# A graph-attention layer on one core: loops over row blocks written out, and the opening rearranged

## The diff under test

TensorE, ScalarE, VectorE and SyncE get their eight row blocks as straight code, with constants in place of the register values that their waits compared with (and a wait on a constant no longer adds to the counter `passed`). The maximum of f2 is taken by a transpose on TensorE, a maximum on VectorE, and a matmul that spreads it over the partitions, instead of by GpSimd. The four sums of h over a quarter of the columns (`quarter`) go from the opening into the first row block, after the third step of each of its first four chunks. VectorE weights two of the first chunk's eight blocks of 128 columns ahead of the first step and the other six after it; GpSimd weights all chunks of the second kind one after another, the first among them, ahead of its loads for the second row block. On ScalarE the exponential of z and the squares go behind signs, and x is loaded ahead of W and a. The new semaphores and the one-element tile `top` are left out here.

```diff
...
-            eng.wait_ge(signal, value).then_inc(passed[eng], 1)
+            if isinstance(value, int):
+                eng.wait_ge(signal, value)
+            else:
+                eng.wait_ge(signal, value).then_inc(passed[eng], 1)
...
-        def over_supers(eng, one):
-
-            one(0, True, False)
-            with eng.Fori(1, S - 1) as s:
-                one(s, False, False)
-            one(S - 1, False, True)
-
-        def weigh(e, link, kind, c):
-
-            blocks = slice(B * c, B * c + B)
-            w = q[:, kind, blocks].rearrange("p (t o) -> p t o", o=1).to_broadcast([P, B, F1])
+        def over_supers(one):
+
+            for s in range(S):
+                one(s, s == 0, s == S - 1)
+
+        def weigh(e, link, kind, t0, t1):
+
+            blocks = slice(t0, t1)
+            wide = sums[:, kind, 0:t1 - t0]
+            w = q[:, kind, blocks].rearrange("p (t o) -> p t o", o=1).to_broadcast([P, t1 - t0, F1])
...
             if e is nc.gpsimd:
-                e.tensor_tensor(wide[:, kind], h[:, blocks], w, ALU.mult)
+                e.tensor_tensor(wide, h[:, blocks], w, ALU.mult)
...
             else:
-                link(e.tensor_tensor(wide[:, kind], h[:, blocks], w, ALU.mult))
-                link(e.tensor_copy(high, wide[:, kind]))
-            return e.tensor_tensor(low, wide[:, kind], high, ALU.subtract)
+                link(e.tensor_tensor(wide, h[:, blocks], w, ALU.mult))
+                link(e.tensor_copy(high, wide))
+            return e.tensor_tensor(low, wide, high, ALU.subtract)
...
+            sp.dma_start(x_all.rearrange("p g e f -> p g (e f)"), x.rearrange("(g p e) f -> p g (e f)", p=P, e=HALF)) \
+                .then_inc(x_loaded, 16)
...
                 sp.dma_start(a_in[:, :], a.rearrange("(c f) o -> f (c o)", c=2)).then_inc(a_loaded, 16)
-            sp.dma_start(x_all.rearrange("p g e f -> p g (e f)"), x.rearrange("(g p e) f -> p g (e f)", p=P, e=HALF)) \
-                .then_inc(x_loaded, 16)
-            rows_in(0)
-            with sp.Fori(1, S) as s:
+            for s in range(S):
...
             own = [2]
-            pool.wait_ge(stat_ready, 1)
-            nc.gpsimd.partition_all_reduce(fmax[:, 0:1], stat[:], P, RMAX).then_inc(fmax_ready, 1)
...
+            for c in range(CH):
+                if c:
+                    pool.wait_ge(parts_ready[1], c)
+                weigh(nc.gpsimd, link, 1, B * c, B * c + B).then_inc(parts_ready[1], 1)
+
...
                 for c in range(CH):
-                    if s == 0 and c + 1 < CH:
-                        pool.wait_ge(parts_ready[1], c + 1)
-                        weigh(nc.gpsimd, link, 1, c + 1).then_inc(parts_ready[1], 1)
...
             nc.scalar.activation(q[:, 1], f12[:, :, 1], ACT.Exp, bias=fmax[:, 2:3], scale=SLOPE).then_inc(q_ready, 1)
-            act.wait_ge(z_ready, 1)
-            nc.scalar.activation(ab[:, :, :, 0], z[:], ACT.Exp).then_inc(ab_ready, 1)
...
                 for c in range(CH):
+                    for i in range(D):
+                        d = c * D + i
+                        if d == 0 and not first:
+                            hold(act, f1row_taken, s * 2)
+                        if d == 2 and not first:
+                            take_low(s - 1)
+                        sign(s, side, d)
+                        if d == 0 and not last:
+                            next_f1(s)
+                        if d == 1 and first:
+                            act.wait_ge(z_ready, 1)
+                            nc.scalar.activation(ab[:, :, :, 0], z[:], ACT.Exp).then_inc(ab_ready, 1)
...
                                              accum_out=squares[:, c:c + 1]).then_inc(squares_ready, 1)
-                    for i in range(D):
-                        d = c * D + i
-                        if d == 0:
-                            if not first:
-                                hold(act, f1row_taken, s * 2)
-                            if not last:
-                                next_f1(s)
-                        if d == 2 and not first:
-                            take_low(s - 1)
-                        sign(s, side, d)
...
-            one(0, 0, True, False)
-            with act.Fori(0, S // 2 - 1) as u:
-                one(u * 2 + 1, 1, False, False)
-                one(u * 2 + 2, 0, False, False)
-            one(S - 1, 1, False, True)
+            for s in range(S):
+                one(s, s % 2, s == 0, s == S - 1)
...
             for product in take_products(dve, "dve", copy):
-                if product in (("h", 6), ("h", 10)):
-                    quarter(product[1] // 4 - 1)
...
                     dve.wait_ge(f12c_ready, 1)
+                    dve.wait_ge(stat_turned, 1)
+                    nc.vector.reduce_max(top[:], f1wide[0:1, 1, 0:P], AX_X).then_inc(top_ready, 1)
...
                     nc.vector.tensor_scalar(bound[:, 1:2], bound[:, 1:2], -1.0, None, ALU.mult).then_inc(bound_ready, 1)
-            quarter(2)
-            dve.wait_ge(fmax_ready, 1)
-            nc.vector.tensor_scalar(fmax[:, 1:2], fmax[:, 0:1], -1.0, None, ALU.mult)
-            nc.vector.tensor_scalar(fmax[:, 2:3], fmax[:, 0:1], -SLOPE, None, ALU.mult).then_inc(shift_ready, 1)
+            dve.wait_ge(top_spread, 1)
+            copy(fmax[:, 0:1], f1wide[:, 1, P:P + 1]).then_inc(top_taken, 1)
+            nc.vector.tensor_scalar(fmax[:, 1:2], f1wide[:, 1, P:P + 1], -1.0, None, ALU.mult).then_inc(top_taken, 1)
+            nc.vector.tensor_scalar(fmax[:, 2:3], f1wide[:, 1, P:P + 1], -SLOPE, None, ALU.mult).then_inc(top_taken, 1)
+            dve.wait_ge(top_taken, 3).then_inc(shift_ready, 1)
...
             nc.vector.tensor_scalar(z[:, 0], z[:, 0], 0.0, None, ALU.min).then_inc(z_ready, 1)
-            quarter(3)
...
             dve.wait_ge(product_made, len(products))
-            for kind in range(2):
-                weigh(nc.vector, link, kind, 0).then_inc(parts_ready[kind], 1)
+            weigh(nc.vector, link, 0, 0, 2).then_inc(parts_ready[0], 1)
...
                         with_sign(s, d)
-                        look(s, c, i)
-                        without_sign(s, d)
+                        if d == 0 and first:
+                            without_sign(s, d)
+                            dve.wait_ge(parts_ready[0], 1)
+                            weigh(nc.vector, link, 0, 2, B).then_inc(parts_ready[0], 1)
+                            look(s, c, i)
+                        else:
+                            look(s, c, i)
+                            without_sign(s, d)
                         if i == 1 and first and c + 1 < CH:
-                            dve.wait_ge(parts_ready[0], c + 1)
-                            weigh(nc.vector, link, 0, c + 1).then_inc(parts_ready[0], 1)
+                            dve.wait_ge(parts_ready[0], c + 2)
+                            weigh(nc.vector, link, 0, B * c + B, B * c + 2 * B).then_inc(parts_ready[0], 1)
+                        if i == 2 and first and c < 4:
+                            quarter(c)
...
                         reciprocal(s - 1)
-            over_supers(dve, one)
+            over_supers(one)
...
                     pe.wait_ge(f12c_ready, 1)
+                    if g == 0:
+                        pe.wait_ge(stat_ready, 1)
+                        nc.tensor.transpose(f1wide[0:1, 1, 0:P], stat[:], ident[:]).then_inc(stat_turned, 1)
+                    else:
+                        pe.wait_ge(top_ready, 1)
+                        nc.tensor.matmul(f1wide[:, 1, P:P + 1], top[:].to_broadcast([1, P]), ident[0:1, 0:1],
+                                         start=True, stop=True).then_inc(top_spread, 1)
...
             turn(0, 0)
+            pe.wait_ge(top_taken, 3)
...
                     if d % D == 0:
-                        for kind in range(2):
-                            pe.wait_ge(parts_ready[kind], d // D + 1)
+                        pe.wait_ge(parts_ready[0], d // D + min(d, 1) + 1)
+                        pe.wait_ge(parts_ready[1], d // D + 1)
+                    if d == 1:
+                        pe.wait_ge(parts_ready[0], 2)
...
-            with pe.Fori(0, S - 1) as s:
-                super_block(s, False)
-            super_block(S - 1, True)
+            for s in range(S):
+                super_block(s, s == S - 1)
...
```

More of the change, by code:

```diff
@@ L83, in gat_layer @@
         stat = sb("stat", [P, 1], F32)
+        top = sb("top", [1, 1], F32)
         bound = sb("bound", [P, 5], F32)
@@ L117, in gat_layer @@
         z = sb("z", [P, 2, NB], F32)
-        wide = sums
         alone, recip, mean, var, rstd, work = (tiny[:, i] for i in range(6))
@@ L128, in gat_layer @@
         product_taken = {"dve": sem("product_taken_dve"), "act": sem("product_taken_act")}
-        stat_ready, fmax_ready, shift_ready = sem("stat_ready"), sem("fmax_ready"), sem("shift_ready")
+        stat_ready, stat_turned, top_ready = sem("stat_ready"), sem("stat_turned"), sem("top_ready")
```

(1 more changed line is left out.)

## The program it belongs to

```python
h = x @ W
f1 = h @ a1
f2 = h @ a2
e = leaky_relu(f1[:, None] + f2[None, :], 0.01)
e = where(adj > 0, e, -1e12)
attention = softmax(e, axis=1)
h_prime = attention @ h
return layernorm(x + elu(h_prime))     # each row, eps 1e-5
```

## Baseline

| | |
|---|---|
| time, median of 3 runs | 731.92 us (731.53 to 733.56) |
| the profiled execution's own time | 730.87 us |
| its span, first to last instruction | 728.7 us |
| busy, TensorE / VectorE / ScalarE / GpSimd | 630.5 / 605.4 / 568.8 / 236.5 us |
| share of the last chain, TensorE / VectorE / "issue" | 74% / 12% / 9% |
| first matmul of the row blocks, end of the last | 38.90 us, 705.71 us |
| instruction queue q8 | 100 packets, 1.64 MB |
| adj loads: first and last issue | 9.2 us, 627.7 us |
| adj loads: issue to landing, min / median / max | 8.2 / 37.1 / 72.4 us |

### One profiled run, no edit

How to read it: one execution, slowest core, us unless ns; L and a number is a source line. 1 busy time by engine, 2 the same in 40 slices (tenths; PEclk the granted TensorE clock), 3 DMA queues, 4 the chain that set the end, 5 groups by cost and what they waited for, 6 DMA issues and landing times.

```text
span 728.7 us, 26078 instructions
## 1 busy us (share of the span) xinstructions
PE 630.5 (87%) x10467; PEld 624.3 (86%) x10467; DVE 605.4 (83%) x1031; ACT 568.8 (78%) x596; POOL 236.5 (32%) x322
## 2 busy tenths in 40 slices
PE   4488888699978999699988999699996999899970
PEld 4488787699978999699988999699996999899970
DVE  2899996589985999689984999579994899888986
ACT  2497786779967999679967899679967999699920
POOL 5153542423334234423234234422244233321110
PEclk9889999899998999999998999899998999999995
DMA  8999999999999999999999999999999999993000
GB/s 169 105 107 106 107 108 107 108 108 108 107 128 108 107 108 123 112 108 108 107 128 107 108 108 111 123 107 108 108 127 108 107 107 108 127 106 35 2 31 16
DMA packets 74418, 75.20 MB, mean 103 GB/s; under 512 B 2624, under 2 KB 74304, under 8 KB 74304
## 3 DMA queue, kind: packets, MB, share of 16 engines
q0 software_dynamic: 67584, 67.12, 97.7%
q1 hardware_dynamic: 4816, 4.49, 2.0%
q10 hardware_dynamic: 1904, 1.84, 0.8%
HBM read 272.66 MB, written 2.10 MB: 377 GB/s over the span
## 4 chain that ended last, share of the span: by engine, by line
PE 74%; DVE 12%; issue 9%; ACT 2%; DMA 1%; POOL 1%; DVEq 0%; SPq 0%; ACTq 0%; POOLq 0%
PE acc L838 57%; PE turned L823 15%; DVE edges L587 2%; DVE edges L581 2%; ACT signs L448 2%; PE turned L780 2%; DVE seen L621 1%; DMA edges<-in_x_dram 1%; PE acc L801 1%; DVE f1row L532 1%; DVE sums L237 1%; DVE sums L532 1%; DVE sums L602 1%; PE acc L808 0%; DVE hcol L538 0%
## 5 line engine op out<-in xcount | busy, mean ns | idle before, releaser
L448 ACT ACTIVATE signs<-f1row,f2huge 128x1024 fp8e4<-128x1024 f32 x512 | 542.5, 1141 | 47.6 <-DVE edges L581 46.9
L838 PE MATMUL acc<-parts,edges 128*128 128x130 f16 x8192 | 524.1, 223 | 53.3 <-issue 37.4
L838 PEld LDWEIGHTS acc<-parts,edges 128*128 128x128 fp8e5 x8192 | 489.2, 99 | 55.7 <-issue 55.4
L581 DVE TENSOR_TENSOR edges<-turned,signs 128x512 int32<-128x512 int32 x256 | 175.0, 684 | 91.5 <-PE turned L823 86.7
L621 DVE TENSOR_TENSOR seen<-seen,marks 128x512 int32<-128x512 int32 x256 | 206.9, 808 | 0.0
L367 POOL DMA_DIRECT2D marks<-in_adj_dram x128 | 97.4, 764 | 318.3 <-DVE seen L621 246.3
L587 DVE TENSOR_TENSOR edges<-turned,edges 128x512 int32<-128x512 int32 x256 | 174.2, 681 | 0.0
L823 PE MATMUL turned<-ident,marks 128*128 128x128 bf16 x2048 | 160.1, 222 | 9.1 <-DVE f1row L532 5.2
L823 PEld LDWEIGHTS turned<-ident,marks 128*128 128x128 bf16 x2048 | 128.3, 100 | 12.1 <-issue 8.4
L421 ACT COPY raw<-acc 128x390 f32<-128x390 f32 (+1 forms) x24 | 9.2, 456 | 59.4 <-PE acc L838 59.4
L245 POOL TENSOR_TENSOR sums<-raw 128x520 f32<-128x520 f32 x7 | 7.8, 1113 | 31.5 <-DVE sums L602 31.5
(11 more groups left out here) (115 smaller groups left out, 214.2 us busy)
## 6 DMA issues: line engine op xcount, KB each, us to landing
marks<-in_adj_dram POOLq DMA_DIRECT2D x128, 512.0 KB, 37.1
edges<-in_x_dram SPq DMA_DIRECT2D x1, 2048.0 KB, 8.5
xin<-in_x_dram SPq DMA_DIRECT2D x8, 256.0 KB, 9.0
out_dram<-dev ACTq DMA_DIRECT2D x7, 256.0 KB, 9.2
out_dram<-dev SPq DMA_DIRECT2D x1, 256.0 KB, 2.1
w_in<-in_L_gnn_W_dram SPq DMA_DIRECT2D x2, 16.0 KB, 2.1
a_in<-in_L_gnn_a_dram SPq DMA_DIRECT2D x1, 0.5 KB, 2.4
```

What stands on the lines that cost most here:

```text
L448: nc.scalar.activation(signs8[:, d % 4, :, c], f1row[:, side], ACT.Relu, bias=f2huge[:, 2 * d + c:2 * d + c + 1], scale=HUGE, saturate=Fal ...
L581: nc.vector.tensor_tensor(pos32[:, d % 4], turned32[:, d % 2], signs32[:, d % 4], ALU.bitwise_and) \
L838: last = nc.tensor.matmul(at(kind, k), made[:, d % 4, P * k:P * k + P, c], parts[:, t, kind], start=(d == 0 and c == 0 and k == k0), stop= ...
```

## Forecast, written ahead of the run

TensorE was taken as the bound between opening and tail, except in the first row block (VectorE busy) and where row blocks meet. 731.9 - 24 - 3 gave about 705 us; predicted 706 us, range 697 to 717.

## Measured

The kernel now needs 3.6% less time.

The changed kernel took 705.05 us (704.91 to 705.11) against 732.65 us (731.53 to 733.56) for the kernel before on the same chip: a ratio of 0.9641, with a 95% interval of 0.962 to 0.9661. The profiled execution spans 703.1 us where before it was 728.7 us.

The account below looks back on a forecast made before the run.

Parts of the forecast that it names:

- Boundaries: Where row blocks meet: writing the blocks out saves about 4 us at each of six turns of TensorE's loop, 24 us.
- the rival that the prediction named: Straight code starves TensorE's instruction supply: 25 more stalls of 1.7 us cost 43 us, about 748 us; slower given 0.04.
- Clock: After the gaps between row blocks: the granted clock falls for a moment after either gap, so nothing was counted.
- Opening: Before the first matmul: it moves from 38.90 to near 34 us, mostly given back in the first block; net 3 us.
- the 3.6 us wait for GpSimd's weighted columns: TensorE's wait for GpSimd's parts, counted with the opening: it should go, within the net 3 us.
- Second bound: The adj stream: DMA share 1.12 at every moment, thinning out only at 655 to 660 us, however fast TensorE is.
- floor: Lowest time set by the adj stream, a last chunk of some 9 us, pipeline and a 23 us tail: near 695 us.

## Looking back

### Why the prediction was right

The prediction was 706 us, and 705.05 us was measured. The main cause was the one it named: TensorE's loop over row blocks cost about 4 us at each of its six turns. With TensorE's loop alone written out in the kernel before, the time was 703.99 us; with that loop alone put back into the changed kernel it was 725.89 us.

Boundaries: the forecast was 5.95 us of gap down to 2.0 us at each of six boundaries, 24 us in all. Measured: the six gaps fell from 35.7 to 11.8 us, which is 23.9 us; what is left is the wait for VectorE to empty PSUM. The row blocks behind the first, numbered 1 to 6, are 25.2 us shorter together by the traces (498.3 to 473.2 us), and 29.8 us shorter (468.5 us) in the run with an eighth of the adj loads left out, where nothing waits for adj. So the boundaries were worth about 6 us more than forecast. The right size of the gap could be read ahead because the last boundary of the kernel before already fell out of the loop and showed the wait that would remain.

What a turn costs: with adj loaded for the first row block only, the gap at a turn was 3.6 us instead of 5.95 us, so of the 3.95 us that a turn cost about 2.3 us came with that traffic. In each of 18 turns, over three traces, the next matmul started 2.06 to 2.27 us after the end of the last packet of the instruction queue inside the gap; beside the adj stream that packet ended 3.2 to 4.2 us after the block's last matmul, without the stream 1.3 to 1.6 us. That fits what the Trainium skill's page "Runtime: NRT & Kernel Launch" says under "Instruction fetch mechanics": a taken branch to a target outside the small window of loaded instructions forces a DMA fetch before execution goes on, while straight code is fetched ahead. The trace agrees: straight code left TensorE's matmuls in the changed kernel no wait for "issue", and the instruction queue moved 83 packets (1.36 MB) instead of 100 (1.64 MB). So the rival that the prediction named, straight code that starves TensorE of instructions, did not occur.

Clock: the prediction counted nothing for it, since the granted clock falls after either gap. That left out about 4 us. In the 5 us from 218 us of the kernel before, behind a turn of the loop, the granted clock is 0.50, the lower level (1.2 GHz); in the 5 us from 208 us of the changed kernel, behind the 2.0 us wait, it is 0.66 on average. At the first boundary, after the same wait of 2.0 us, it does not fall (1.00 from 131 to 136 us), and the block behind it is the shortest of blocks 1 to 6, 76.73 us against 78.2 us or more. Over blocks 1 to 6 TensorE was busy 460.3 us before and 456.4 us in the run with an eighth of the adj loads left out, with the same 7776 matmuls: about 4 us of the 6 that the forecast lacked. Most of the rest is a wait of 0.4 us for a copy by VectorE (`f1row`) in each of these blocks before, which is gone too.

Opening: a net gain of 3 us was forecast from the new opening; the traces do not show it. The first matmul was forecast near 34 us and came at 35.10 us instead of 38.90 us, but the first row block, in which the four sums join VectorE, got longer, as the prediction said it would, and that took back nearly everything: beside the old opening with TensorE's loop alone written out, the first matmul comes 3.2 us earlier (38.33 to 35.10 us) and the block takes 3.0 us more (91.8 to 94.8 us). It ends at 132.05 us before and at 129.92 us after, and already at 130.16 us with that loop alone written out: the new opening is worth 0.2 us there, and the rest came from writing out TensorE. With TensorE's loop put back, the rest of the change was worth 3.2 us (725.89 against 729.1 us), but there the first block ended at 132.53 us, no earlier than before, and the gain came later; why is open. That this sum matches the forecast of 3 us is luck. Two steps failed. First, that the 3.6 us wait for GpSimd's weighted columns would go: it moved to the first step, where TensorE now waits 3.05 us for them. Second, the prediction did not see that x, loaded ahead of W, delays the start: the first GpSimd instruction behind its memsets moved from 8.3 to 11.2 us, and with it the first load of adj. With W and a ahead of x again the first block ended at 128.18 us and the kernel took 702.05 us, so by the traces this step of the change costs 1.7 us in the first block and about 3 us at the end. Without it the new opening is worth 2.0 us at the end of the first block (130.16 to 128.18 us).

Second bound: the adj stream was named as a bound close by, with a floor near 695 us; it was taken for out of reach. It was reached. TensorE waits 5.0 us for adj in the last two blocks; with an eighth of the stream left out these waits are gone, the two blocks are 6.0 us shorter together, and the time is 699.80 us. The floor was put too low, for the last chunk was ready at 667.85 us, about 35 us before the end at 703.1 us: the stream started 2.9 us later than assumed, and its end was read some us too early from the window in which it thins out.

The sum: the whole change measures no better than TensorE's loop alone written out, 0.9641 (0.962 to 0.9661) against 0.9657 (0.9619 to 0.9694) of the time before. That the forecast came within 1 us is in part luck: the gain at the boundaries was put about 6 us too low, the loss of 6.0 us to adj was left out, and the 3 us of the opening came from elsewhere.

### What to carry to other kernels

Where an engine's "issue" gaps come once per turn of its loop, compare them with a boundary that is already written out: the difference, times the turns, is what writing out is worth (here 24 us of about 30), and here only the loop of the binding engine needed it. Ahead of such a gain, look for the stream that is busy at every moment: its start and length, and what has to follow its last piece, give the time below which the other engines' gains are no longer seen. Loads that many engines wait for at the start should not stand behind a large one that is needed later.

### What the runs showed of the hardware

A turn of TensorE's loop cost about 1.6 us beyond the 2.0 us in which VectorE empties PSUM, with the DMA engines nearly idle, and about 3.9 us beside a stream that kept them at a share of 1.12. The next matmul followed the last instruction packet inside the gap by 2.06 to 2.27 us in either case; only the packet came later beside the stream. So the price of a turn depended on traffic that has nothing to do with it.

GpSimd's first instruction behind its memsets waited 7.3 us for nothing that the profile shows when the small loads of W were issued first, and 10.3 us when the load of x, 2 MB, was. The Trainium skill's "GPSIMD Engine Reference" says under "Instruction dispatch" that the first call into freshly loaded GpSimd code pays a load of about 6 us that no instruction shows; here a configuration instruction stands at 1.2 us in both traces, and the wait behind it is longer than that figure, and 3.0 us longer with the load of x in front. That the wait is this load was not tested apart.
